# A two-layer decoder on one core: routing in two groups with cards, three streams whose head and body run in one piece, keys and values loaded in two turns, and a new table of turns

## The diff under test

1. Routing leaves the loop. C1 only copies its router logits into a tensor for all samples (`logits`). Two groups of samples, 0 to 11 and 12 to 15, are routed at once: the first during iterations 16 and 17 (turns r of new strings `ROUTE`), the second in iteration 18 (turns p). 24 or 8 token tiles are worked on in one instruction.
2. Instead of rows, cards of 8 bytes (token, gate) are sorted: one indirect DMA on POOL for each of 128 tokens and choice, 48 for group 0 and 16 for group 1. The normalised rows are written unsorted (`rows_dram`) by SP. A card's DMA reads 128 cards per tile into SBUF (`cards`), and POOL gathers the tile's rows by them with an indirect DMA.
3. A, C0 and L have no capital letters any more: head and body of a sample are one generator, in one iteration. Only C1's head stays at the end of the iteration before.
4. Keys and values are two pieces on SP. PE waits for one semaphore of keys.
5. All strings are new. `N_SURE` is 40, `N_DRAIN` 14. The tile loops run to `N_SURE` before they wait for the late plan.

```diff
+GROUPS = ((0, B - 4), (B - 4, B))
+N_SURE = ((2 * GROUPS[0][1] * S - E * (P - 1)) // P) // 2 * 2
-N_DRAIN = 8
+N_DRAIN = 14
+WHOLE = ("A", "C0", "L")
...
+        def whole(lane, n):
+            yield from lane(n, True)
+            yield from lane(n, False)
...
+                    programs[turn] = whole(stages[name], n) if name in WHOLE else stages[name](n, False)
+                if name not in WHOLE and (not isinstance(it, int) or 0 <= n + 1 < B):
+                    programs[turn.upper()] = stages[name](n + 1, True)
...
+                        after(sp, t, "norm", n, 2)
+                        sp.dma_start(rows_dram[bass.ds(n * S, S), :].rearrange("(t p) c -> p t c", p=P), t["h6"][:, :, :]) \
+                          .then_inc(t["sem"]["rows_out"], 16)
...
+            def load_cards(i):
+                lo, n = ((0, N_SURE), (N_SURE, N_LATE))[i]
+                with sp.Fori(lo, lo + n) as j:
+                    row = sp.value_load(plan[0:1, 1, bass.ds(j, 1)], min_val=0, max_val=E * CAP)
+                    sp.dma_start(cards[:, bass.ds(j, 1)].rearrange("p o c -> p (o c)"), cards_dram[bass.ds(row, P), :]) \
+                      .then_inc(cards_in[i], 16)
             def other_weights():
+                sp.wait_ge(plan_step, PLAN_SURE)
+                sp.wait_ge(carded, 16 * N_CARDS[0])
+                load_cards(0)
                 for e in range(E // 2):
                     announce(e)
...
-                        for e in range(2):
-                            for tile in range(TB):
-                                pool.indirect_dma_start(
-                                    hs_dram[:, :], bass.IndirectOffsetOnAxis(ap=t["posi"][:, e, tile:tile + 1], axis=0),
-                                    t["h6"][:, tile, :], None).then_inc(s["sorted"], 16)
...
+            def gather(j, q):
+                if j < N_SURE:
+                    pool.wait_ge(cards_in[0], 16 * N_SURE)
+                else:
+                    pool.wait_ge(cards_in[1], 16 * N_LATE)
+                if j >= 2:
+                    pool.wait_ge(hT_ps, j - 1)
+                rows = GROUPS[0][1] * S if j < N_SURE else B * S + P
+                pool.indirect_dma_start(hin[:, q], None, rows_dram[0:rows, :],
+                                        bass.IndirectOffsetOnAxis(ap=cards[:, j, 0:1], axis=0)).then_inc(h_in[q], 16)
...
+            def scatter_cards(i):
+                n = N_CARDS[i] // 2
+                pool.wait_ge(placed, i + 1)
+                for tile in range(n):
+                    for k in range(2):
+                        pool.indirect_dma_start(cards_dram[:, :], bass.IndirectOffsetOnAxis(ap=card_at[:, k, tile:tile + 1], axis=0),
+                                                card[:, tile, k, :], None).then_inc(carded, 16)
+                    yield
...
+                for j in range(4):
+                    gather(j, j % 2)
+                    yield
                 for j in range(N_DRAIN):
+                    gather(j + 4, j % 2)
+                    yield
                     scatter(j, j % 2)
                     yield
...
 ORDER = {
-    "SP": "aadDAB",
-    "Pool": "bdddbccbadbdDBCA",
-    "ScalarE": "bdddbbaaddccabbcddccdbbadbbdddcaDDBCBDABAC",
-    "TensorE": "dbabdccdbadbdcbdadbadbadbcdcadbcdbdbdbcbbcddaccadccabbDDBCBA",
+    "SP": "babaaddDD",
+    "Pool": "dbcdadbcbcbadbD",
+    "ScalarE": "bcbcdbadabdabbaccdadcbbccddbbdbadbddcaDDD",
+    "TensorE": "dbdcbcbdacbaadbadbcdbabdacdcbabdcdbcdbdbcdbdbcbcdacdcabbaDD",
+    "VectorE": "bbccdaddadcbbbbbcddccddbcbbbbcdadaddbbabbcddacbbdadcbbaadddccabbbccccbbbbbdbcbDDbbba",
 }
 DRAIN = {
-    "Pool": "dddxdxxxdxxxx",
-    "TensorE": "ddddddddxxdxdxdxxdxdxxdxxxxxdxxdxxxdxxxxxxxxxxxxxxxxxxxxx",
+    "Pool": "dxdxdxxxxxxxdxxxxxxxxxxxxxxxxxxxxxppppppppxx",
+    "TensorE": "dddxdxdxdxdxxdxxdxxdxxdxdxxdxxdxxxxdxdxxdxxxxxxxxxxxxxxxxxxxxxxxxxxxxxxxxxxxxxxxxxxp",
 }
+ROUTE = {
+    16: {
+        "Pool": "dbcddbcbcbrrrrdrrbrrrDr",
+        "TensorE": "dbdcbcbdcbdbdbcrdbbdcdcbbdcdbcdbdbcdbdbcbcdcdcbbDD",
...
+    17: {
+        "Pool": "drcrrdrdrcrcrrrrrrrrdD",
+        "TensorE": "ddccdcddcddcdcdcdcddcddccdcdcDD",
...
```

More of the change, by code:

```diff
@@ L319, in carry, with run @@
             eng.tensor_tensor(t["small"][:, col:col + 1], table("row"), table("row"), ALU.add)
-        def run(eng, engine, stages, it, context, tiles, late):
+        def whole(lane, n):
+            yield from lane(n, True)
+            yield from lane(n, False)
+        def run(eng, engine, stages, it, context, route, tiles, late):
             programs = {}
@@ L325, in run @@
                 programs["x"] = context
+            if isinstance(it, int) and it in ROUTE:
+                programs["r"] = route
             if isinstance(it, int) and it == LAST:
@@ L348, in iterate @@
                     between[it]()
-                run(eng, engine, stages, it, context, tiles, late)
+                run(eng, engine, stages, it, context, route, tiles, late)
         programs = ctx.enter_context(ExitStack())
@@ L612, in tiles, with route, late @@
+            def route():
+                yield from scatter_cards(0)
+            def late():
+                pool.wait_ge(cards_in[0], 16 * N_SURE)
+                yield from scatter_cards(1)
+            def tiles():
+                after(pool, tC1, "rows_out", GROUPS[0][1], 0)
+                after(pool, tC1, "stored", GROUPS[0][1], 0)
+                for j in range(4):
+                    gather(j, j % 2)
+                    yield
                 for j in range(N_DRAIN):
+                    gather(j + 4, j % 2)
+                    yield
@@ L625, in _ @@
-            scatter(NJ - 1, 0)
+            after(pool, tC1, "rows_out", B, 0)
+            for j in range(N_DRAIN, NJ):
+                if j + 4 < NJ:
+                    gather(j + 4, j % 2)
+                scatter(j, j % 2)
         @block.scalar
@@ L814, in context, with rows_sb @@
                     yield
-            def load(j, q):
-                if isinstance(j, int) and j == N_EARLY:
-                    after(act, tC1, "sorted", B, 0)
-                row = act.value_load(plan[0:1, 1, bass.ds(j, 1)], min_val=0, max_val=E * CAP)
-                act.dma_start(hin[:, q], hs_dram[bass.ds(row, P), :]).then_inc(h_in[q], 16)
-            def rows_sb(j, q, load_next=True):
+            def rows_sb(j, q):
                 act.wait_ge(hT_ps, j + 1)
@@ L1276, in tiles, with route_part, route, late @@
                     yield
-            def none():
-                return
-                yield
+            def route_part(i, bank):
+                n = NT if i == 0 else TB * (GROUPS[i][1] - GROUPS[i][0])
+                pe.wait_ge(gates, i + 1)
+                picked = chosen[:, 0:n].rearrange("p t e -> p (t e)")
+                pe.matmul(bank[:, 0:n * E], table("before"), picked, start=True, stop=True)
+                pe.matmul(bank[:, NT * E:(NT + n) * E], table("ones"), picked, start=True, stop=True).then_inc(route_ps, 1)
+                yield
+            def route():
+                after(pe, tA, "x_out", B, 0)
+                yield from route_part(0, tA["ps"][:, 0])
+            def late():
+                after(pe, tC1, "logits", B, 0)
+                yield from route_part(1, tC1["ps"][:, 0])
             iterate(pe, "TensorE", {"A": stage_A, "C0": stage_cross(tC0, 0), "L": stage_L, "C1": stage_cross(tC1, 1)}, context(),
-                    tiles(), none())
+                    route(), tiles(), late())
             def step(j, q):
@@ L1755, in _ @@
             iterate(dve, "VectorE", {"A": stage_A, "C0": stage_cross(tC0, 0), "L": stage_L, "C1": stage_cross(tC1, 1)}, context(),
-                    tiles(), late())
+                    route(), tiles(), late())
             def step(j, q):
@@ L1797 @@
 KV_OUTS = 14
-N_DVE_INIT = 14
+N_DVE_INIT = 13
 def arrays_of(i):
```

380 lines of the change are left out of this document (183 added, 197 removed).

## The program it belongs to

```python
logits = jnp.einsum('bsh,eh->bse', x, router_w)
probs = jax.nn.softmax(logits, axis=-1)
weights, indices = jax.lax.top_k(probs, K)          # K = 2 of E = 8
weights = weights / (weights.sum(axis=-1, keepdims=True) + 1e-06)
h13 = jnp.einsum('bsh,ehi->bsei', x, w13)
gate, up = jnp.split(h13, 2, axis=-1)
h = jax.nn.silu(gate) * up
y = jnp.einsum('bseh,eho->bseo', h, w2)
```

## The kernel as it stood

| | us |
|---|---|
| median of three runs (1878.96 to 1881.38) | 1881.24 |
| the profiled execution's own time | 1880.68 |
| its span, first to last instruction | 1878.8 |
| x_out of A, sample 0 | 94.4 |
| x_out of L, samples 13, 14, 15 | 1231.05, 1305.97, 1375.06 |
| PE starts the first expert tile | 1407.16 |
| SP issues the first write to the output | 1862.72 |

### One profiled run, no edit

How to read it: one execution, slowest core, us unless ns; L and a number is a source line. 1 busy time by engine, 2 the same in 40 slices (tenths; PEclk the granted TensorE clock), 3 DMA queues, 4 the chain that set the end, 5 groups by cost and what they waited for, 6 DMA issues and landing times. The chain is left out here.

```text
span 1878.8 us, 32851 instructions
## 1 busy us (share of the span) xinstructions
PE 1627.8 (87%) x9842; PEld 1237.3 (66%) x9843; DVE 1016.7 (54%) x2911; ACT 771.9 (41%) x1786; POOL 548.2 (29%) x839
## 2 busy tenths in 40 slices
PE   3778898988989989889898898987869999999995
PEld 3656676866768768677686776855545556665563
DVE  1145576766767667685676866755354333333331
ACT  2334364463644636446265363533313233333331
POOL 2012224133242332422424324232112322222222
PEclk9878898999989999999899998988669999999998
DMA  5310111111101111011111111130061222222224
GB/s 172 81 34 17 20 22 23 27 31 29 22 21 29 27 29 22 21 40 16 29 22 26 35 15 30 26 147 21 8 224 35 51 42 45 44 43 42 45 45 109
DMA packets 201768, 82.96 MB, mean 44 GB/s; under 512 B 158212, under 2 KB 196596, under 8 KB 199924
## 3 DMA queue, kind: packets, MB, share of 16 engines
q1 hardware_dynamic: 173248, 49.96, 11.7%
q0 software_dynamic: 13296, 17.83, 5.5%
q10 hardware_dynamic: 15172, 14.50, 2.7%
HBM read 47.64 MB, written 38.80 MB: 46 GB/s over the span
## 5 line engine op out<-in xcount | busy, mean ns | idle before, releaser
L1239 PE MATMUL ps<-w_experts,hT 128*128 x568 | 263.4, 606 | 5.3 <-issue 2.6
L561 POOL TENSOR_TENSOR s_C<-s_C,small_C 128x616 f32<-128x616 f32 x64 | 84.7, 1324 | 413.1 <-DVE small_C L1438 413.1
L1239 PEld LDWEIGHTS ps<-w_experts,hT 128*128 128x128 f32 x568 | 103.2, 192 | 115.5 <-issue 115.3
L1710 DVE SCALAR_TENSOR_TENSOR th<-th,ps 128x512 f32<-128x512 f32 x71 | 48.8, 688 | 208.0 <-ACT th L839 208.0
L1036 PEld LDWEIGHTS ps<-vmain_C,pT_C 128*128 128x128 f32 x1024 | 132.8, 198 | 26.5 <-ACT pT_C L721 16.0
L1036 PE MATMUL ps<-vmain_C,pT_C 128*128 128x34 f32 x1024 | 136.3, 279 | 11.6 <-ACT pT_C L721 11.5
L1260 PE MATMUL ps<-w_experts,innerT 128*128 x568 | 136.1, 383 | 1.3 <-ACT innerT L853 0.8
L713 ACT ACTIVATE s_C<-s_C 128x512 f32<-128x512 f32 x128 | 80.9, 632 | 112.7 <-DVE s_C L1442 49.9
L606 POOL DMA_INDIRECT sum_scratch<-y,to x71 | 110.5, 1556 | 35.7 <-issue 35.7
L1260 PEld LDWEIGHTS ps<-w_experts,innerT 128*128 128x128 f32 x568 | 103.5, 192 | 13.6 <-issue 2.2
L1433 DVE TENSOR_TENSOR s_C<-ps,tab 128x616 f32<-128x616 f32 x32 | 25.6, 800 | 157.9 <-PE ps L1021 156.4
(11 more groups left out here) (270 smaller groups left out, 3749.7 us busy)
## 6 DMA issues: line engine op xcount, KB each, us to landing
hin<-sorted_rows ACTq DMA_DIRECT2D x71, 130.0 KB, 2.1
w_experts<-in_w SPq DMA_DIRECT2D x8, 1024.0 KB, 10.5
vw_A<-v_scratch SPq DMA_DIRECT2D x256, 22.0 KB, 1.8
w<-in_proj SPq DMA_DIRECT2D x4, 1024.0 KB, 8.6
x_A<-in_x SPq DMA_DIRECT2D x16, 256.0 KB, 3.0
v_scratch<-v_A SPq DMA_DIRECT2D x16, 256.0 KB, 2.2
kbd_C<-keys_of_context SPq DMA_DIRECT2D x256, 9.6 KB, 1.6
sum_scratch<-x_out_C SPq DMA_DIRECT2D x16, 256.0 KB, 2.2
```

Source lines behind the costliest of these rows:

```text
L561: pool.tensor_tensor(t["s"][:, u % 2], t["s"][:, u % 2], mx.unsqueeze(2).broadcast_to([P, HH, SC]), ALU.subtract).then_inc(s["shift_p"], 1)
L1239: last = pe.matmul(gu[:, q, g], hT[:, q, k], w13(e, k, g), start=(k == 0), stop=(k == KD - 1))
L1710: dve.scalar_tensor_tensor(th[:, q], th[:, q], 1.0, gu[:, q, 0], ALU.add, ALU.mult).then_inc(gated_done, 1)
```

## On the chip

The edit saved 2.7% of the run time.

The changed kernel takes **1830.9 us** (median of 4, 1820.5 to 1834.4) against 1880.7 of the kernel before beside it: ratio **0.973**, 95% interval 0.969 to 0.977. The profiled execution took 1828.7 us, span 1826.9. The forecast was 1823.

A forecast was written before the change was run, and what follows sets the result against it. The prediction took PE to bound the expert tiles, and PE's waits at the seam plus lowered clock to slow the loop. From 1880.7 us, -73 - 7 - 2 + 22 + 3 = -57 gave 1823 us, range 1778 to 1872.

The forecast's parts named there:

- rival 3: Expert tiles: POOL becomes the bound, a tile takes 7.7 us, the whole 1939 us; chance 0.07.
- rival 4: Loop: the circle is only cut elsewhere, iterations stay at 77.9 us, the whole takes 1904 us; chance 0.05.
- Rival 1: Loop: the gap only moves and the clock stays low, 75.4 us an iteration, 1866 us in all; chance 0.16.
- The loop, -73 forecast: Twelve full iterations: each falls 6.1 us, 77.9 to 71.8, by 3.9 less idle and 2.2 of clock.
- The clock term: PE in the loop: half of the loss to low clock is won, 2.2 us an iteration, bounds nothing and 4.4.
- rival 2: Card loads take 0.8 us each and the seam runs at full clock: about 1778 us; chance 0.15.
- the route work itself is costed at nothing: Loop: routing ran on engines with room, its cost to PE already inside the gap; no separate gain from removing it.
- The story of the seam: PE's 4.4 us wait before C1's head, behind POOL's sorting DMAs, closes: some 6 us of work covers a 5 us chain.
- Keys and values: costed at nothing: Loop loads on SP: C1's keys are issued 5 us later, covered by the rest of L's and A's work.
- Iterations 16 and 17, -2 forecast: Added routing steps and 48 POOL DMAs against two closed seams and removed sorting DMAs: -2 us, bounds -8 and +12.
- The start of the tiles, +22 forecast: Before the first expert tile: 40 card loads at 1.3 us on SP delay it by 22 us, bounds +2 and +42.
- Tiles and tail, +3 forecast: Expert tiles: C1's attention and late DVE steps added, late-plan stall removed: +3 us, bounds -5 and +15.

The follow-up runs named there:

- Run 5: Changed kernel with 36 small spare steps on DVE per iteration in iterations 4 to 14, two behind each turn of C1's body: 1881.7 us, ratio 1.001.
- run 1: Kernel before, with POOL's turn of four sorting DMAs moved behind the four heads: 1839.3 us, ratio 0.980.
- run 3: Changed kernel with 5.1 us of spare work on POOL ahead of C1's first rstd in the loop: 1897.3 us, ratio 1.011.
- run 4: Changed kernel with 1.45 us of spare work on POOL ahead of C1's first rstd in the loop: 1851.7 us, ratio 0.984.
- run 2: Kernel before, with POOL's sorting DMAs behind the heads and PE's pieces behind L's last projection in the changed kernel's order: 1913.1 us, ratio 1.018.
- run 6: Changed kernel with C0's keys and values issued by SP in one piece, ahead of A's body turn: 1939.0 us, ratio 1.033.
- run 8: Changed kernel with first experts' weights behind C0's keys and values, and POOL's card stores behind its other turns of iteration 17: 1874.4 us, ratio 0.998.
- Run 12: Changed kernel with weights behind C0's keys and values, card loads counted in parts, and late routing spread over tiles 5 to 19: 1756.3 us, ratio 0.936.

## Afterwards

### Why the prediction was right, and where it was wrong

**Right in sign and place.** The loop is where it pays, the seam closes, the tiles' period stays at 6.02 us (rival 3 asked for 6.8), PE stands over 30 us ahead of the first tile with C1's attention unfinished, and the change is more than another cut of the circle (rival 4). Rival 1's 75.4 us an iteration didn't come. One of my own signs of being wrong did: PE waited for keys, in iteration 16.

**The loop, -73 forecast, -104 measured: mis-sized, and for a reason that was wrong.** Of the 8.7 us that an iteration lost, some 5.1 are idle time (3.9 forecast) and some 3.6 busy time, nearly all by the higher clock (2.2 forecast): PE was busy 69.5 us on the mean of three stretches before, and is 65.9 now. The clock term was mis-sized twice. I took half of what the clock could give, and all of it came, 1.00 in the loop, which I had only in rival 2. It was less than the 4.4 that I had as the whole, as "0.04 x 76.67 = 3.1 us" reads too much out of the clock: busy time fell only from 68.2 to 65.9 against the faster kind, 2.4 us, and the low stretch holds idle time too (0.7 us ahead of the query projection in the earlier trace rows). The step that failed with it is "the route work itself is costed at nothing". Run 5 puts as many small steps on DVE and loses 4.6 us an iteration, 1.1 of waits and the rest granted clock; that the routing's own chain would cost the same at its own places isn't shown.

The story of the seam was half true: run 1 shows that POOL's four DMAs made 1.4 us of the 4.4 us wait, not all. The claim that the gap closes because PE gets 6 us of work for a chain of 5 holds in the changed kernel (5.6 for 5.6; runs 3 and 4 find 0.5 to 0.8 us of slack), but run 2 shows that it doesn't hold alone.

On the clock the Trainium skill (TensorE: Matmul & The Clock Gate, A second HAM failure mode) speaks of brief idles that come often. The runs bear it out only in part: waits of 0.5 to 1.0 us in four places left the clock at 1.00, also when five of them summed to 4.0 us (run 4), while one of 1.7 us near the iteration's end in a sum of 4.1 (run 5) took 2.1 us of busy time in one iteration and 4.8 in the one before it. What decides between those was not found.

**Keys and values: costed at nothing, and right only because of the split.** I named the cover as "the rest of L's and A's work", and thought of the keys. What would have been late is A's input (run 6). A's loads stand in the forecast only as what queues behind, without a price. The 8.5 us an iteration of run 6 stayed away because the change orders the loads as it does, and not for a reason that I gave.

**Start, -7 forecast, -12.6 measured**, just outside its bounds (-12); no run takes it apart.

**Iterations 16 and 17, -2 forecast, +14 measured, outside the bounds (+12).** Two things. The keys behind 6 MB of weights, 9.6 us of wait, weren't in the sum: I followed the keys' move only inside the loop, and not past the weights that SP issues at the start of iteration 16. And POOL's 48 stores, whose lateness I listed turn by turn, were set off against gains; run 8 prices them at 15 to 20 us.

**The start of the tiles, +22 forecast, +40 measured, inside its bounds.** SP started 8 us later (L's output +4.3, not -3.7), as the norm ahead of the rows' store came later: it starts 7.7 us ahead of L's output, where I had it 14.6 ahead; the loads took 58.3 us, not 52; from the last load to the tile it was 9.3 us, not 6.2. The total for one load, 1.46 against 1.3, was near for a wrong reason: the read of the row number is 266 ns here and not the 680 of the earlier trace rows,

```profile
L488 SPq TENSOR_LOAD <-plan x71: 263/266/558, 1275.5 to 1532.9; - x71
...
L489 SPq DMA_DIRECT2D cards<-sorted_cards x71: 342/346/398, 1276.6 to 1533.6; - x71
```

and the rest is register work, the DMA's 346 ns, branches and the time between instructions. The Trainium skill (DMA: Bandwidth & Descriptors, Latency and other measured facts) has a floor of about 600 ns for such a read. The trace disagrees, all 71 are below it, and the estimate of 45 us that went with it missed the 58.3 by more than mine.

**Tiles and tail, +3 forecast, +11 measured, inside its bounds.** The DVE bunch, put at 4 us, made a wait of 6.8; POOL's stores made one of 4.1 that I hadn't. Both cost clock. Run 12 takes both away.

In sum the start and the loop gave 37 us more than forecast, and the three terms behind them took 42 us more. The total met the forecast because the errors cancelled, not because the steps held: that is luck.

### What to carry to other kernels

Where TensorE's clock can fall, small steps on a half-idle engine needn't be free: look at what they do to a wait of about one microsecond, and price the clock with it. When a load moves in a queue, look at each load that then stands behind it and which engine has it at the head of its own queue, and look at the special iterations as well as the loop. And before an engine waits for a count of many transfers, ask how many of them the first consumer needs: a count in three parts was worth 51 us here by the marks in the traces and 40 by the medians, nearly as much as the whole change.

### What the hardware showed that I had not expected

An iteration with 3.0 us of PE's idle time in four places ran wholly at 2.4 GHz (granted clock 1.00). With 1.1 us more (run 5), the same matmuls took 4.8 us more, with 0.50 granted (1.2 GHz) in the last twelfth; the next iteration, with the same waits, lost 2.1; with 1.0 us more in other places (run 4) none was lost. Small loads issued behind 6 MB of others on the same queue landed 11.9 to 13.7 us after their issue, where the median of such loads is 1.6 us. A read of a row number into a register took 266 ns on SP here (median of 71) and 680 in the kernel before (median of 8); why they differ is not shown.
